# Reordering VectorE, ScalarE and GpSimd work of rows 0 to 3 in a fused attention kernel

### What does this kernel compute?

```python
proj = t_emb @ W_ada.T + b_ada
scale, shift = (proj[:, :C], proj[:, C:])
h = (x - mu) * jax.lax.rsqrt(var + LN_EPS)
h = h * (1.0 + scale[:, None, :]) + shift[:, None, :]
q = h @ Wq.T                       # then split into 16 heads of 64
c_kv = h @ Wkd.T
k, v = c_kv @ Wku.T, c_kv @ Wvu.T  # then split into 4 heads of 64
q = q * cos + _rotate_half(q) * sin
k = k * cos + _rotate_half(k) * sin
attn = jax.nn.softmax(q @ k.T / sqrt(64))
out = (attn @ v) @ Wo.T
return x + out
```

### What was edited?

On VectorE, the turn of row 0's k and the copy of the upper half of row 1's h are taken ahead of row 2's aggregate of moments and its normalising; the normalising and the transpose of x of row 2 come behind the turn of row 0's second q. The maxima of row 1's first two groups are taken ahead of row 3's normalising and of row 0's y. On GpSimd, row 2's inverse deviation comes behind the second half of row 1's h. On ScalarE, row 1's second q and first exponentials come ahead of row 0's y. No instruction is added or taken away.

```diff
@@ scalar
             split_qt_hi(1, 0)
             split_ckvt_hi(2)
+            split_qt_hi(1, 1)
+            exps(1, 0)
             split_y_hi(0, 0)
-            exps(1, 0)
-            split_qt_hi(1, 1)
             exps(1, 1)
@@ vector
             split_chunk_lo(10)
-            prepare_x(2)
-            normalise(2)
             dve.wait_ge(tables_loaded, 16)
             turn_k(0)
+            row_stats(2)
+            halves_counted(2)
             dve.wait_ge(h_upper, 2)
             dve.wait_ge(q_done[0], 1)
             dve.wait_ge(q_done[1], 1)
             dve.tensor_copy(*half_of_h(0, 1)).then_inc(h_hi, 1)
             square_k(0)
+            aggregate(2)
             turn_q(0, 0)
-            square_x(2)
             square_q(0, 0)
             turn_q(0, 1)
+            normalise(2)
             square_ckv(1)
+            square_x(2)
             split_chunk_lo(11)
             split_kt_lo(0)
             split_chunk_lo(12)
@@ vector
             split_chunk_lo(18)
+            maxima(1, 0)
+            maxima(1, 1)
             normalise(3)
             square_x(3)
-            maxima(1, 0)
             split_y_lo(0, 0)
             row_stats(4)
             halves_counted(4)
-            maxima(1, 1)
+            invert(1, 0)
             aggregate(4)
-            invert(1, 0)
             maxima(1, 2)
@@ gpsimd
             split_ckvt_lo(0)
-            inverse_deviation(2)
             pool.wait_ge(h_lower_hi, 2)
             split_half_lo(0, h_lower_ready)
             add_k(0)
             pool.wait_ge(h_hi, 2)
             split_half_lo(1, ht_ready)
+            inverse_deviation(2)
             add_q(0, 0)
```

### Where does the old version spend its time?

How to read it: one execution, slowest core, us unless ns; L and a number is a source line. 1 busy time by engine, 2 the same in 40 slices (tenths; PEclk the granted TensorE clock), 3 DMA queues, 4 the chain that set the end, 5 groups by cost and what they waited for, 6 DMA issues and landing times.

```text
span 2093.0 us, 33855 instructions
## 1 busy us (share of the span) xinstructions
PE 2044.3 (98%) x10184; PEld 1632.3 (78%) x10184; DVE 1362.3 (65%) x2458; ACT 839.6 (40%) x2837; POOL 962.9 (46%) x777
## 2 busy tenths in 40 slices
PE   6799999999999999999999999999999999999998
PEld 3678878888888888888888888887888888888875
DVE  5866656656656656656656656656666666666653
ACT  2444344344344344343343343343343343343341
POOL 0544444445445445445445445445445445445432
PEclk9999999999999999999999999999999999999999
DMA  9445445445445445445445445455445445445443
GB/s 380 117 115 139 114 124 138 114 124 138 113 125 138 113 125 138 112 126 138 112 127 138 111 127 138 111 128 138 111 128 136 112 128 133 115 129 133 105 109 91
DMA packets 308323, 271.80 MB, mean 130 GB/s; under 512 B 107856, under 2 KB 271824, under 8 KB 307280
## 3 DMA queue, kind: packets, MB, share of 16 engines
q1 hardware_dynamic: 308304, 271.58, 48.7%
HBM read 86.37 MB, written 34.08 MB: 58 GB/s over the span
## 4 chain that ended last, share of the span: by engine, by line
PE 94%; DMA 1%; DVE 1%; SPq 1%; POOL 1%; ACT 1%; issue 0%; DVEq 0%; ACTq 0%; POOLq 0%
PE bank_g L389 17%; PE bank_h L389 17%; PE bank_a L389 16%; PE bank_b L389 16%; PE bank_c L389 13%; PE bank_h L477 3%; PE bank_g L477 3%; PE bank_a L461 2%; PE bank_d L461 2%; PE bank_f L461 2%; PE bank_e L461 2%; SPq L240 1%; DMA ada_w<-in_w_ada 1%; DMA q_raw<-qsq 0%; POOL q_nat L1074 0%
## 5 line engine op out<-in xcount | busy, mean ns | idle before, releaser
L1074 POOL TENSOR_TENSOR q_nat<-q_nat,turned 128x512 f32<-128x512 f32 x128 | 206.8, 1615 | 635.8 <-DVE turned L768 635.8
L389 PE MATMUL bank_g<-wo,yt 128*128 128x512 f32 x1536 | 379.4, 396 | 0.0
L389 PE MATMUL bank_h<-wo,yt 128*128 128x512 f32 x1536 | 372.4, 392 | 0.0
L389 PEld LDWEIGHTS bank_g<-wo,yt 128*128 128x128 f32 x1536 | 283.5, 188 | 110.5 <-issue 51.9
L389 PE MATMUL bank_b<-wq,ht 128*128 128x512 f32 x1536 | 363.4, 392 | 3.4 <-DVE turned L768 3.4
L389 PE MATMUL bank_a<-wq,ht 128*128 128x512 f32 x1536 | 361.4, 390 | 1.8 <-ACT pb L613 1.8
L389 PEld LDWEIGHTS bank_a<-wq,ht 128*128 128x128 f32 x1536 | 289.3, 188 | 63.1 <-issue 2.6
L389 PEld LDWEIGHTS bank_b<-wq,ht 128*128 128x128 f32 x1536 | 285.4, 189 | 60.8 <-issue 3.7
L389 PEld LDWEIGHTS bank_h<-wo,yt 128*128 128x128 f32 x1536 | 284.3, 188 | 59.3 <-issue 1.6
L602 ACT ACTIVATE qt<-q_raw 128x512 fp32r<-128x512 f32 x128 | 144.6, 1130 | 443.1 <-DMA q_raw<-qsq 443.1
L1062 POOL TENSOR_TENSOR qt<-q_raw,qt 128x512 fp32r<-128x512 f32 x128 | 200.0, 1562 | 85.8 <-ACT qt L602 85.8
(11 more groups left out here) (101 smaller groups left out, 2910.7 us busy)
## 6 DMA issues: line engine op xcount, KB each, us to landing
xs<-in_x SPq DMA_DIRECT2D x64, 512.0 KB, 3.9
xt<-xsq SPq DMA_DIRECT2D x256, 128.0 KB, 2.8
q_raw<-qsq SPq DMA_DIRECT2D x512, 64.0 KB, 2.1
pa<-psq SPq DMA_DIRECT2D x256, 128.0 KB, 2.6
pb<-psq SPq DMA_DIRECT2D x256, 128.0 KB, 2.7
res<-in_x SPq DMA_DIRECT2D x64, 512.0 KB, 3.5
out_y<-res SPq DMA_DIRECT2D x128, 256.0 KB, 2.8
ada_w<-in_w_ada SPq DMA_DIRECT2D x8, 1024.0 KB, 11.7
```

What stands on the lines that cost most here:

```text
L389: mm = pe.matmul(bank_ap, stationary(s, k), moving(m, k), start=(k == n_k[0] and (s, m) == PASSES[0]), stop=(k == n_k[1] and (s, m) == PAS ...
L1074: pool.tensor_tensor(q_nat[:, :], q_nat[:, :], turned[:, :], ALU.add).then_inc(q_added[n], 1)
```

### How long did it take before?

| | before |
|---|---|
| median of 3 runs | 2095.69 us (2095.34 to 2096.22) |
| profiled execution, its time | 2094.81 us |
| profiled execution, its span | 2093.0 us |
| TensorE busy | 2044.3 us (98%) |
| VectorE busy | 1362.3 us (65%) |
| GpSimd busy | 962.9 us (46%) |
| ScalarE busy | 839.6 us (40%) |
| chain that ended last | TensorE 94%, each other engine or queue at most 1% |
| mean granted TensorE clock | 0.993 |

### Faster or slower?

Change in run time: -0.24%.

The changed kernel takes 2090.08 us (median of 13 runs, 2089.44 to 2091.98). The kernel before, measured beside it in as many runs, takes 2095.36 us (2093.38 to 2097.10). The ratio is 0.9976, with a 95% interval from 0.9969 to 0.9983: 5.28 us faster, 3.6 to 6.5 us by the interval.

A forecast was written before the change was run, and what follows sets the result against it. TensorE is busy without gaps in the steady state, so only the first hundred microseconds can change. 2095.7 - 2.8 + 0.2 = 2093.1 us, between 2090.8 and 2095.7.

The forecast's parts named there:

- 2.8 us won in the later half: Row 1's second q and maxima taken sooner: what is left of the gain at row 2's q product, 2.8 us.
- 0.2 us lost in the earlier one: Row 2's x steps ahead of row 0's second q copy: between 0.5 us won and 0.8 lost, 0.2 lost in the middle.
- the scores come 3.5 us sooner: Row 1's second scores: ScalarE takes q at 101.1 instead of 104.68, scores at about 103.9, 3.5 us sooner.
- Not all of it stays: Maxima put off x's normalising and transpose by 1.3 us; next x lands at 107.5, row 2's q product about 111.5.
- the price of the normalising: Row 2's normalising on VectorE, moved ahead of row 0's second q copy, taken to cost 1.76 us.
- Row 2's q product began at 114.35 in the kernel before: Old start in the chain of waits, set against about 111.5 in the new order, leaving 2.8 us.

The follow-up runs named there:

- ScalarE's order alone: The kernel before with only ScalarE's new order, row 1's second q ahead of its first exponentials, VectorE as before: 2091.62 us in its one run.
- VectorE's alone: The kernel before with only VectorE's new order, row 1's first two groups of maxima ahead of row 3's x: 2093.64 us in its one run.
- the earlier half alone: The kernel before with only VectorE's and GpSimd's moves around row 2's moments: 2094.14 us, ratio 0.9993 (0.9984 to 1.0003).

### Why the forecast had the right direction and half of the size

The forecast was 2.8 us won in the later half, 0.2 us lost in the earlier one, 2.6 us in all. The kernel got 5.28 us faster. The main cause is the later half: taking row 1's maxima ahead of row 3's x, and row 1's second q ahead of the exponentials on ScalarE, cut TensorE's wait ahead of the second scores from 6.06 to 2.62 us. That half alone gave 3.64 us (2091.14 against 2094.78 us, with an interval from 2.3 to 6.3 us).

- **Row 1's second q has landed by 101.1, ScalarE copies it at once, and the scores come 3.5 us sooner.** Held: ScalarE took it at 100.48 and the scores began at 103.38 instead of 107.44, 0.61 us of it because q was sent that much sooner (96.44 instead of 97.05).
- **Not all of it stays, because the next x lands later and row 2's q product waits for the third group's exponentials.** Held in kind: the product waits 1.65 us and begins at 110.70 instead of 114.19, 3.49 us sooner. 2.88 us of that lies behind the sending of q (14.26 us from there to the product instead of 17.14), where 2.8 was forecast; that the two fit so well hangs on the one profile of the kernel before, as the last point shows. With ScalarE's order alone or VectorE's alone 1.9 us arrive there.
- **Row 2's normalising (1.76 us) and transpose of x move ahead of row 0's second q, whose copy is put off: 0.2 us lost in the middle.** This step failed: it priced VectorE's delay and left out the queue of transfers. VectorE did end the transpose of that q 0.51 us later, at 72.41 instead of 71.90. But in the kernel before, this q then stood in the queue, which issues in a fixed order and had been issuing without a pause since the first q: it came behind x's transfers and was sent at 72.91, 1.01 us after its transpose. With the first q sent 2.00 us sooner (62.52 instead of 64.52) the queue had issued x's load by 70.85, and the second q was sent 0.07 us after its transpose, at 72.48. It was also taken sooner after its sending, 5.03 us instead of 5.71, with the load of the next x sent 2.23 us ahead of it instead of 0.69. So its copy came 1.11 us sooner, and row 2's latent product began 0.66 us sooner. In all six profiled kernels with the old order here q was sent 0.69 or 0.70 us behind that load and taken 5.23 to 5.89 us later; in all four with the new order it was 2.23 to 2.25 us behind the load and taken 4.55 to 5.03 us later. That the load is what slows q's transfers is argued from these figures; no run moved it alone.

  Within VectorE's delay the forecast also had the price of the normalising wrong: it took 0.81 us at its new place. At its old place it began at 56.66, just after GpSimd had begun to split h at 56.59; at the new one it began at 63.89, ahead of GpSimd's sum at 64.05, and that sum took 1.79 us where one in the kernel before, at 66.05, took 1.28. The Trainium skill, "SBUF — State Buffer", section "Who interferes with whom", states of VectorE in a mode that uses both of its port pairs, which this operation can enter, and of GpSimd that whoever issues first gets the shared ports for the whole instruction and the other blocks. The trace agrees, with 0.81 us for the first comer and 1.76 us for the one behind. GpSimd's delay cost nothing, because its sum ended at 65.84 and VectorE came to transpose it only at 71.29.

  With the earlier half alone the time fell by 0.64 us, with an interval that holds zero; the trace of that kernel has the latent product 0.42 us sooner. Counted from row 0's latent product, ahead of everything that is moved, row 2's began after 45.42 us on average in the four profiled kernels with this half and after 46.15 us in the six without it, 0.7 us sooner, though the two sets overlap (45.01 to 46.01 and 45.55 to 46.62 us).
- **Row 2's q product began at 114.35 in the kernel before, so 2.8 us are left.** This term was too small. The sum took one profile's time after the long wait for the time of every execution. After a wait of 5.3 to 6.1 us TensorE runs at its lower clock for a while (the first group of scores after it took 1.65 us instead of 0.98 in the four profiles with such a wait), and how long differs. From sending q to row 2's q product these four kernels (the kernel before as it was and in two forms altered in the last rows, and the one with the earlier half alone) took 17.14, 17.28, 17.84 and 18.62 us, on average 17.72. The forecast stood on the shortest of them. Four with the later half (alone, the changed kernel, and the changed kernel in the same two forms, one of which has six unread products ahead of this product) took 14.26 to 14.81 us, on average 14.49, which makes 3.2 us of it. The difference to the one profile's figure is time at the lower clock, which puts off row 2's q product in the old order and hardly in the new one. In the slowest of the first four the granted clock was 0.50 from 106.0 to 113.0, while in the three profiled kernels with both halves it was 1.00 from 102 to 109, over the scores and the output product that followed 2.6 us of waiting. A short wait did not always keep the clock up: with the later half alone, after 1.89 us of waiting, it was 0.58 from 106 to 109, and with ScalarE's order alone, after 2.49 us, the first group of scores took 1.65 us. But in these two the product still waited for its exponentials at the end, for 0.21 and 1.41 us, so the lower clock did not set its start. The Trainium skill, "TensorE: Matmul & The Clock Gate", section "What's actually happening", names the two levels, 1.2 and 2.4 GHz, and calls the number of slow products variable from run to run. The profiles agree, with 17.14 to 18.62 us after 5.3 to 6.1 us of waiting.

Put together, the halves measured 3.64 and 0.64 us, 4.28 in all, where 2.8 won and 0.2 lost were forecast. Two comparisons of the kernel before with the changed kernel, altered in the last rows in the same way, gave 4.29 us each: once with the last row's q put behind an output product, once with TensorE kept busy through the last waits and, in the changed kernel, also through its wait at row 2's q product. In the profiles of the second comparison both kernels took 57.5 us from the last row's q product to the end, so there the difference was made before the last rows. By these runs some 4.3 us are made at the start of the rows.

The remaining 1.0 us of the 5.28 is not settled. In the profiled pair the last row's q product took 7.30 us before and 5.72 us after, through the clock alone, which is 1.58 us of the 4.7 us between the spans. But the four kernels with one half alone, or one move of the later half, had 5.68 to 5.72 us there, and three of them 7.34 to 7.41 us in a product of the last output, where both kernels of the pair had 5.78: another draw. Whether the changed kernel draws the lower clock less often at the end was not shown. The kernel before also measured 2094.78 and 2094.95 us beside the later runs, 0.4 to 0.6 us under its 2095.36 us, and the interval of the first comparison, 3.6 to 6.5 us, holds 4.3.

### What carries over to other kernels?

Where one engine is busy throughout, look for its waits in the first rows and ask of each which engine held the operand it waited for, and behind what: here data that had landed some 4.0 us after its sending, at about 101.1, stood 3.6 us behind work that waited for something else. Ask the same of the queue of transfers: an operand that is ready later costs nothing as long as it stood waiting there before (0.5 us later here, against 1.0 us in the queue). An instruction's time in a trace can hold its neighbour's interference, so do not carry the slow copy's time to the new place: look at the same instruction elsewhere (here 0.84 us in the median, 1.76 at the worst). And a stretch after a long wait of TensorE is one draw of its clock; take it from several executions, or give it as a range, before it goes into a sum of a few microseconds.

### What did the runs show of the hardware?

The same products ran at either clock after waits of nearly the same length. Row 2's q product took 5.73 us after 1.65 us of waiting and 7.34 us after 1.91 us (granted clock 0.76 on average) in two kernels that are the same up to there; the last row's q product took 7.30 us once and 5.68 to 5.72 us in five other profiles, after 1.78 or 1.79 us. With such waits filled by unread products the granted clock was 1.00 from 2030 us to the end in the kernel before, and there it paid by itself: 2093.15 us against 2094.95 us. The changed kernel took 2088.86 us with them; its 2090.08 us without them was not measured beside that.

VectorE's normalising of one x took 0.80 us at the least, 0.84 us in the median and 1.76 us when GpSimd's instruction had begun 0.07 us ahead of it.
